# Joining the byte masks of two adjacency slabs with two vector operations over the pair instead of three over single slabs

**Profiler page.** One profiled execution on the slowest core, in us unless ns is written; L12 is line 12 of the kernel. 1 busy time (PEld: TensorE's weight loads), 2 busy tenths in 40 slices (PEclk: granted clock), 3 DMA queues, 4 the chain that ended last, 5 costly groups with the idle time before them and its releaser, 6 DMA issues.

```text
span 1000.1 us, 24012 instructions
## 1 busy us (share of the span) xinstructions
PE 965.9 (97%) x9098; PEld 850.9 (85%) x9098; DVE 924.6 (92%) x2379; ACT 887.9 (89%) x1038; POOL 202.4 (20%) x210
## 2 busy tenths in 40 slices
PE   7899779999999999999999999999999999999996
PEld 7798779988888888888888888888888888888885
DVE  5999888799999999999999999999998989999996
ACT  5899999799998999989998998999998988999861
POOL 0244021021311212021221302131131203112131
PEclk9999989999999999999999999999999999999998
DMA  9787799999999999999999999999999999999910
GB/s 293 274 318 245 260 330 342 281 340 323 297 304 301 345 328 326 318 290 351 333 320 317 328 309 327 348 310 321 334 307 319 322 302 311 331 346 321 320 31 27
DMA packets 226341, 301.34 MB, mean 301 GB/s; under 512 B 70256, under 2 KB 95024, under 8 KB 226096
## 3 DMA queue, kind: packets, MB, share of 16 engines
q10 hardware_dynamic: 142992, 251.49, 80.5%
q1 hardware_dynamic: 83232, 48.29, 18.2%
HBM read 280.82 MB, written 4.23 MB: 285 GB/s over the span
## 4 chain that ended last, share of the span: by engine, by line
PE 64%; DMA 12%; DVE 11%; ACT 7%; issue 3%; ACTq 2%; POOL 0%; DVEq 0%; SPq 0%; POOLq 0%
PE acc L1118 30%; PE psT L1121 28%; DMA slabs<-in_adj_dram 11%; ACT mask L494 3%; PE acc L1124 3%; DVE x_sign L768 3%; ACT x_sign L538 3%; ACTq L322 2%; PE acc L1059 1%; DVE shared L781 1%; DVE shared L789 1%; DVE values L719 1%; PE psT L1049 1%; DVE scratch L781 1%; DVE shared L759 0%
## 5 line engine op out<-in xcount | busy, mean ns | idle before, releaser
L1118 PE MATMUL acc<-values,shared 128*128 128x258 f16 x3840 | 858.7, 272 | 4.7 <-DVE scratch L803 2.7
L1121 PE MATMUL psT<-values,shared 128*128 128x258 f16 x3584 | 797.7, 273 | 0.0
L494 ACT ACTIVATE mask<-slabs 128x2048 uint8<-128x2048 int32 x256 | 487.3, 1905 | 53.0 <-DMA slabs<-in_adj_dram 29.4
L1118 PEld LDWEIGHTS acc<-values,shared 128*128 128x128 fp8e4 x3840 | 376.7, 98 | 56.9 <-issue 4.3
L1121 PEld LDWEIGHTS psT<-values,shared 128*128 128x128 fp8e4 x3584 | 343.3, 96 | 52.7
L538 ACT ACTIVATE x_sign<-s_row,steep_t 128x512 uint8<-128x512 f32 x512 | 338.8, 711 | 6.6 <-DVE shared L781 5.3
L768 DVE TENSOR_SCALAR x_sign<-s_row,neg_t 128x512 uint8<-128x512 f32 x512 | 248.9, 527 | 0.0
L789 DVE SCALAR_TENSOR_TENSOR shared<-shared 128x256 int32<-128x256 int32 x448 | 205.8, 500 | 0.0
L781 DVE SCALAR_TENSOR_TENSOR shared<-shared,x_sign 128x256 int32<-128x256 int32 x448 | 186.2, 456 | 4.8 <-issue 2.1
L421 POOL TENSOR_TENSOR scratch<-mean_wh,empty 128x512 f32<-128x512 f32 x15 | 18.4, 1229 | 391.7 <-DVE rden L819 391.7
L762 DVE SCALAR_TENSOR_TENSOR shared<-mask,shared 128x256 int32<-128x256 int32 x118 | 66.8, 566 | 4.1
(11 more groups left out here) (121 smaller groups left out, 536.4 us busy)
## 6 DMA issues: line engine op xcount, KB each, us to landing
slabs<-in_adj_dram ACTq DMA_DIRECT2D x464, 512.0 KB, 8.8
slabs<-in_adj_dram SPq DMA_DIRECT2D x48, 512.0 KB, 5.6
values<-in_x_dram SPq DMA_DIRECT2D x16, 256.0 KB, 5.6
scratch<-in_x_dram ACTq DMA_DIRECT2D x16, 256.0 KB, 8.2
s_row<-s_line SPq DMA_DIRECT2D x1, 3840.0 KB, 11.9
out_dram<-scratch ACTq DMA_DIRECT2D x15, 256.0 KB, 11.3
shared<-shared SPq DMA_TRANSPOSE x112, 8.5
out_dram<-scratch SPq DMA_DIRECT2D x4, 64.0 KB, 1.5
```

The lines of the kernel that those rows point to most:

```text
L494: nc.scalar.activation(mask[n % MB], slab[n % RING], ACT.Sign).then_inc(mask_ready, 1)
L1118: ins = mm(acc[r][:, 0:2 * C1], pos[:, at:at + P], values_of[:, 0:2, :], start=start, stop=stop and apart, skip_group_check=True)
L1121: return mm(neg_acc[r][:, 0:2 * C1], neg[:, at:at + P], values_of[:, 2:4, :], start=start, stop=stop, skip_group_check=True)
```

**Old kernel.**

- median of 3 runs: 1005.62 us (1000.68 to 1005.74)
- profiled execution: 1001.91 us, its span 1000.1 us
- PE busy: 965.9 us (97%)
- VectorE (DVE) busy: 924.6 us (92%)
- ScalarE (ACT) busy: 887.9 us (89%)
- GpSimd (POOL) busy: 202.4 us (20%)
- DMA: 301.34 MB, mean 301 GB/s
- longest chain, by engine: PE 64%, DMA 12%, DVE 11%, ACT 7%

**Task.**

```python
Wh = h @ W                                        # 8192 x 128
a1, a2 = (a[:Fout, 0], a[Fout:, 0])
e = (Wh @ a1)[:, None] + (Wh @ a2)[None, :]       # 8192 x 8192
e = jnp.where(e > 0, e, ALPHA * e)
e = jnp.where(adj > 0, e, MASK_VAL)               # adj: int32, 8192 x 8192, zeros and ones
attention = jax.nn.softmax(e, axis=1)
h_prime = attention @ Wh
x = _layernorm(x + jax.nn.elu(h_prime), axis=-1)
```

**Patch.** The four byte masks become one array, in which slabs 2e and 2e+1 lie side by side. Nothing is packed at an even slab any more. At the odd slab one operation joins, in both masks at once, the upper half shifted by one bit to the lower half (512 words per partition, in place in the byte masks), and a second one joins the two results into the packed array (256 words). `pack_ready` is raised by 2 at the end of the second operation, in place of 1 after the even and 1 after the odd slab, so both byte masks of a pair come free at the same moment. The wait for the packed buffer now stands before the second operation.

```diff
-        mask_bytes = [sb(f"mask{k}", [P, SLAB], U8) for k in range(MB)]
+        masks = sb("masks", [P, MB * SLAB], U8)
+        mask_bytes = [masks[:, k * SLAB:(k + 1) * SLAB] for k in range(MB)]
         mask = [m[:, :].rearrange("p (q m h) -> p q h m", q=2, h=2) for m in mask_bytes]
-        mask_ints = [m[:, :].bitcast(I32).rearrange("p (q w) -> p q w", q=2) for m in mask_bytes]
+        mask_pairs = masks[:, :].bitcast(I32).rearrange("p (e k q w) -> p e q k w", k=2, q=2, w=SLAB // 8)
...
             def pack(n):
 
+                if n % 2 == 0:
+                    return
                 e = n // 2
-                pair = packed[pack_slot(e)]
-                low, high = mask_ints[n % MB][:, 0, :], mask_ints[n % MB][:, 1, :]
+                low, high = mask_pairs[:, e % (MB // 2), 0], mask_pairs[:, e % (MB // 2), 1]
                 dve.wait_ge(mask_ready, n + 1)
-                if n % 2 == 0:
-                    if pack_slot_used_by(e) >= 0:
-                        wait_turned(dve, pack_slot_used_by(e))
-                    nc.vector.scalar_tensor_tensor(pair, high, 1, low, ALU.logical_shift_left,
-                                                   ALU.bitwise_or).then_inc(pack_ready, 1)
-                else:
-                    dve.wait_ge(pack_ready, n)
-                    nc.vector.scalar_tensor_tensor(pair, low, 2, pair, ALU.logical_shift_left,
-                                                   ALU.bitwise_or).then_inc(join_step, 1)
-                    dve.wait_ge(join_step, e + 1)
-                    nc.vector.scalar_tensor_tensor(pair, high, 3, pair, ALU.logical_shift_left,
-                                                   ALU.bitwise_or).then_inc(pack_ready, 1)
+                nc.vector.scalar_tensor_tensor(low, high, 1, low, ALU.logical_shift_left,
+                                               ALU.bitwise_or).then_inc(join_step, 1)
+                if pack_slot_used_by(e) >= 0:
+                    wait_turned(dve, pack_slot_used_by(e))
+                dve.wait_ge(join_step, e + 1)
+                nc.vector.scalar_tensor_tensor(packed[pack_slot(e)], low[:, 1], 2, low[:, 0], ALU.logical_shift_left,
+                                               ALU.bitwise_or).then_inc(pack_ready, 2)
```

**Forecast.** TensorE was taken to bound the steady state, so VectorE's saving counted only in the ramp (2 us) and most of ScalarE's added wait was absorbed: 1003.5 us, two below the median before, range 996 to 1012.

**Outcome.** Change in run time: +5.2%.

The changed kernel takes 1055.15 us (median of four runs, 1052.32 to 1059.01); the median of the kernel before is 1003.49 us, with a fourth run added to the three above. The ratio is 1.0524, with a 95% interval of 1.0491 to 1.0557: slower by 5%. The profiled execution has a span of 1051.3 us against 1000.1.

What follows compares the result with a forecast made beforehand.

Steps and rivals of the forecast that it cites:

- TensorE sets the pace in the steady state: From 150 us on TensorE is the limit, busy 199.66 of the 200 us between 500 and 700 us.
- Most of the wait is absorbed: At ScalarE's normalizations, most of the 2.3 us wait for the later even-mask release was expected not to cost time.
- The mechanism: At the pair's release, the even mask comes free later, so ScalarE's normalization waits 2.3 us.
- 7% of free time: In the steady state ScalarE has 7% of its time free, expected to help absorb the wait.
- four slabs of buffer: Four slabs of split words stand between VectorE and TensorE, expected to help absorb ScalarE's wait.
- The path for "slower": One 2.3 us wait per group reaches TensorE, less VectorE's 1.2 us: 15 us over 14 groups, 1021 us; chance 0.23.
- The saving of VectorE: In pack, 0.25 to 0.4 us less per pair, true relief 0.15 to 0.3; 30 to 50 us of busy time.
- The price of the wide operation: In pack, the new 512-word operation was priced at 0.69 us, the length of an addition of 516 columns.
- The 2 us of gain in the ramp: About eight ramp pairs lie on the path and save 0.25 us each, 2 us, less where ScalarE paces.

**Why the prediction was wrong.**

**The main cause.** The change raises the semaphore for the byte masks once per pair, after the odd slab. ScalarE's normalization of an even slab thereby waits for a step of VectorE that lies one step later than before. With this joint release alone, put into the otherwise unchanged kernel, the time was 1051.66 us, 4.9% above before; the whole change cost 5.2%. With the change left as it was and a ring of six masks in place of four, the time was 997.4 us, 0.5% under before. What was lost is ScalarE's lead, the distance by which it may run ahead of VectorE, and not the time of any operation.

In the rows of the changed kernel below, L495 is the normalization, L754 and L759 are the wide (512 words) and the narrow (256 words) operation that join a pair, and L765 is VectorE's comparisons. In those of the kernel before, L494 is the normalization, and L755, L759 and L762 are the three operations that join a pair.

**"TensorE sets the pace in the steady state" was right for the kernel before, and it stopped being true.** One group's stretch, from the store of one group's output to the next, before (first fence) and after (second): length in us, then PE, PEld, DVE, ACT and POOL busy, granted clock, DMA share and GB/s:

```profile
637.03:693.82 56.79, 56.79 (x513) 49.46 (x512) 54.99 (x141) 53.03 (x60) 11.52 (x11) 1.00 1.08 318
```

```profile
666.13:726.75 60.62, 58.53 (x513) 50.19 (x511) 53.46 (x133) 52.62 (x60) 11.37 (x11) 0.97 1.05 304
```

ScalarE's work in a group is 52.6 us. It could wait 56.8 - 53.0 = 3.8 us per group and still keep up with TensorE. These are all its waits in that group after the change, in its timeline (start, length, idle before and who ended it):

```profile
679.10 1.91 ACT L495 ACTIVATE masks<-slabs 128x2048 uint8<-128x2048 int32 x1 [2.65 <-DVE shared L759]
688.31 1.91 ACT L495 ACTIVATE masks<-slabs 128x2048 uint8<-128x2048 int32 x1 [3.05 <-DVE shared L759]
709.35 1.91 ACT L495 ACTIVATE masks<-slabs 128x2048 uint8<-128x2048 int32 x1 [1.08 <-DVE shared L759]
716.57 1.91 ACT L495 ACTIVATE masks<-slabs 128x2048 uint8<-128x2048 int32 x1 [1.05 <-DVE shared L759]
```

They sum to 7.83 us, and 52.62 + 7.83 = 60.45 is all but 0.17 us of the group. Such a sum comes out for any engine whose waits are all listed, so it doesn't show by itself who sets the pace. That is shown by the chain of work that ended last, in which VectorE and ScalarE have 66% and TensorE 13%, where TensorE had 64% before, and by the later release alone bringing the loss. The pace is now set by the loop of ScalarE and VectorE, with the waits inside. In the group shown of the kernel before it waited for pack twice, 2.36 us together:

```profile
659.67 1.91 ACT L494 ACTIVATE mask<-slabs 128x2048 uint8<-128x2048 int32 x1 [2.01 <-DVE shared L762]
686.04 1.91 ACT L494 ACTIVATE mask<-slabs 128x2048 uint8<-128x2048 int32 x1 [0.35 <-DVE shared L762]
```

**"Most of the wait is absorbed" is the step that failed.** The mechanism was seen in advance, even with its size of a single wait (2.3 us expected; 1.05 to 3.05 measured), but it was taken for one wait per group and set against 7% of free time and four slabs of buffer. There were four waits, 7.8 us, against 3.8 us of idle time in all before, of which 2.4 us were already waits for pack. The path for "slower" charged one wait less a gain of VectorE, 1.1 us in each of 14 groups, and gave 1021 us; measured were 3.55 us per group. The outcome was on the side that had been given a chance of 0.23.

**The waits feed each other.** VectorE's timeline of the changed kernel around the same group turn:

```profile
673.70 0.35 DVE L795 SCALAR_TENSOR_TENSOR scratch<-acc,alpha,scratch 128x129 f32<-128x129 f32 x1 [2.94 <-ACT rest_part L559]
...
678.58 0.43 DVE L759 SCALAR_TENSOR_TENSOR shared<-masks 128x256 int32<-128x256 int32 x1
...
684.42 1.79 DVE L765 TENSOR_SCALAR x_sign<-s_row,neg_t 128x512 uint8<-128x512 f32 x2
686.13 1.52 DVE L754 SCALAR_TENSOR_TENSOR masks<-masks 128x512 int32<-128x512 int32 x1
687.79 0.42 DVE L759 SCALAR_TENSOR_TENSOR shared<-masks 128x256 int32<-128x256 int32 x1
```

and ScalarE's, just before it:

```profile
671.24 1.91 ACT L495 ACTIVATE masks<-slabs 128x2048 uint8<-128x2048 int32 x1
673.06 0.35 ACT L558 ACTIVATE scratch<-psT,beta 128x129 f32<-128x129 f32 x1
```

In the kernel before ScalarE came early to the same work (the evacuation, in which the two engines read out a group's sums) and waited there for TensorE:

```profile
645.84 0.37 ACT L557 ACTIVATE scratch<-psT,beta 128x129 f32<-128x129 f32 x1 [0.27 <-PE psT L1121]
```

After the change ScalarE comes to the evacuation late, at 673.06, as it still had a normalization to finish. VectorE sits idle for 2.94 us until the first part is there. Its next pack (narrow operation, 678.58) is late by that much, and ScalarE, whose next even normalization hangs on it, waits 2.65 us until 679.10. The second long wait, 3.05 us, follows a stretch in which VectorE is slow while GpSimd works (the rows below): the pair of comparisons at 684.42 takes 1.79 us, where 0.88 is usual, and the wide operation 1.52 instead of 0.68.

```profile
684.30 1.24 POOL L423 TENSOR_TENSOR scratch<-scratch 128x512 f32<-128x512 f32 x1
...
685.96 1.15 POOL L425 TENSOR_TENSOR scratch<-scratch,rscale 128x512 f32<-128x512 f32 x1
```

This stretch is not new. In the kernel before, too, the same comparisons took 1.80 us beside GpSimd's work, and the wait of 2.01 us at 659.67 came behind them:

```profile
656.14 1.80 DVE L768 TENSOR_SCALAR x_sign<-s_row,neg_t 128x512 uint8<-128x512 f32 x2
```

The change made this wait 1.04 us longer; the waits of 2.65, 1.08 and 1.05 us have only one of 0.35 us against them.

**The four slabs of buffer don't cover the group turn.** The first matmul of a group needs the sums of the last one to be read out, whatever is in the buffers of split words. TensorE's timeline there, and the stretch with its granted clock (0.76, the figure behind the five engines):

```profile
672.23 0.28 PE L1118 MATMUL psT<-values,shared 128*128 128x258 f16 x1
674.59 0.27 PE L1115 MATMUL acc<-values,shared 128*128 128x258 f16 x1 [2.09 <-DVE scratch L800]
...
675.26 0.36 PE L1115 MATMUL acc<-values,shared 128*128 128x258 f16 x1
675.41 0.42 PE L1118 MATMUL psT<-values,shared 128*128 128x258 f16 x1
675.63 0.42 PE L1115 MATMUL acc<-values,shared 128*128 128x258 f16 x1
```

```profile
673.00:680.00 7.00, 5.41 (x34) 4.17 (x35) 6.02 (x17) 4.35 (x12) 0.00 (x0) 0.76 1.07 339
```

The gap from 672.23 to 674.59 costs 2.36 - 0.11 = 2.25 us. After it, 16 matmuls start about 0.21 us apart instead of 0.11, the pace of 1.2 GHz in place of 2.4, which costs TensorE another 1.6 us. Together that is 3.85 us, and the group is 60.62 - 56.79 = 3.83 us longer: in this group TensorE loses all its time at the turn.

The clock, however, isn't what makes the group longer. At five of the 13 turns with a wait the granted clock stayed at 1.00, and the stretches from store to store in which they lie took 60.25 to 62.86 us. Those with a slow stretch took 60.57 to 61.38, the one before the last store left out, in which part of ScalarE's work is missing. These are two of the five, in the columns of the stretches above:

```profile
422.16:483.25 61.09, 58.14 (x520) 49.78 (x518) 53.74 (x133) 52.88 (x60) 11.38 (x11) 1.00 1.06 302
...
726.75:787.00 60.25, 57.83 (x518) 49.68 (x517) 53.23 (x132) 52.26 (x60) 11.38 (x11) 1.00 1.02 306
```

Without the slow stretch TensorE only stands idle for longer, 2.95 and 2.42 us against the 2.09 us of the group at 666 us. So the slow stretch costs the group nothing that can be seen. The period comes from the loop of ScalarE and VectorE.

**The saving of VectorE was mis-sized too.** Forecast were 0.15 to 0.3 us of true relief per pair and 30 to 50 us less of VectorE's busy time; the busy time fell by 15.3 us. In a stretch where nothing disturbs VectorE, the start times tell what pack costs; before:

```profile
732.26 0.41 DVE L755 SCALAR_TENSOR_TENSOR shared<-mask 128x256 int32<-128x256 int32 x1
732.60 0.74 DVE L789 SCALAR_TENSOR_TENSOR shared<-shared 128x256 int32<-128x256 int32 x2
...
734.73 0.41 DVE L759 SCALAR_TENSOR_TENSOR shared<-mask,shared 128x256 int32<-128x256 int32 x1
735.17 0.43 DVE L762 SCALAR_TENSOR_TENSOR shared<-mask,shared 128x256 int32<-128x256 int32 x1
735.52 0.76 DVE L789 SCALAR_TENSOR_TENSOR shared<-shared 128x256 int32<-128x256 int32 x2
```

and after:

```profile
727.53 0.69 DVE L754 SCALAR_TENSOR_TENSOR masks<-masks 128x512 int32<-128x512 int32 x1
728.35 0.43 DVE L759 SCALAR_TENSOR_TENSOR shared<-masks 128x256 int32<-128x256 int32 x1
728.69 0.75 DVE L786 SCALAR_TENSOR_TENSOR shared<-shared 128x256 int32<-128x256 int32 x2
```

Before it is 0.34 + 0.44 + 0.35 = 1.13 us, after 0.82 + 0.34 = 1.16 us: no saving. The price of the wide operation, 0.69 us, was right where nothing disturbs it. What was missed is the dependence: the narrow operation needs the wide one's result and starts 0.13 us after its end, while independent ones start 0.07 us before the end of the one in front. Of the three old operations, the even slab's stood alone, followed by other work, and only one of the two links was exposed. That old link was also the cheaper one: the third operation started 0.03 us after the end of the second. Between 200 and 980 us all links of either kind look like these, 0.12 to 0.14 us for the new and 0.03 to 0.04 us for the old. Why the new one takes longer is not shown. Where VectorE is slowed, the two are somewhat cheaper by their means (1.29 against 1.50 us), but with six masks in both kernels the joined and the separate packing took 997.4 and 997.83 us. The Trainium skill, "VectorE: DVE Perf Modes", section "Rules for kernel authors", says to cut the number of chained operations and not the semaphores. This case doesn't bear that out, and the measurement decides: with one operation fewer, at the same number of words, the undisturbed stretch has 1.16 against 1.13 us.

**The 2 us of gain in the ramp can't be seen.** The first output store, after more than two groups, is at 177.1 us where it was at 175.7.

**What to carry to other kernels.**

When a change joins two releases into one, count how many steps each waiting engine may still run ahead. Then compare the sum of all its waits in a period, and not one of them, with its idle time in the same period. An engine that is off the critical path and has idle time left can still become the one that sets the pace, if its lead is what hides the moments at which the engines need each other. Here one step less cost 5%, and two more buffers in idle memory gave it back. And where an engine has lost time, look at the periods in which a suspected cause is missing: the groups without the slow clock were no shorter than those with it.

The Trainium skill, "Perfetto Trace Analysis", section "Optimization Strategy", reads a gap that keeps coming back on the engine that should be saturated as a possible sign of too few buffers; TensorE's waits at 13 group turns agree, and six masks removed them.

**What was unexpected of the hardware.**

A stop of TensorE of 2.09 us at the group turn at 674.59 us was followed by a stretch at half the clock: full pace for the first 0.8 us, then 16 matmuls 0.21 us apart, 1.6 us lost for TensorE. The length of the stop alone doesn't tell whether this follows. Of the 13 turns with a wait, eight were followed by a stretch at half the clock, after stops of 1.95 to 5.38 us, and five were not, after stops of 1.24 to 2.79 us. A stop of 2.79 us stands on both sides: the 14 us from the store of the group show a granted clock of 0.88 around the first and of 1.00 around the second.

```profile
240.21:254.21 14.00, 11.21 (x88) 8.99 (x87) 10.80 (x30) 11.34 (x18) 0.00 (x0) 0.88 1.04 334
...
483.25:497.25 14.00, 11.21 (x102) 9.55 (x100) 10.80 (x30) 11.34 (x18) 0.00 (x0) 1.00 1.00 324
```

The second surprise is the cost of a dependence between neighbouring VectorE operations: 0.82 us from start to start for one of 0.69 us whose result the next one needs, 0.34 us for one of 0.43 us followed by one that doesn't need it.
